# Tile-to-tile copies of keys and values moved to GpSimd, and the ternary FFN's clip done per quarter

**Profiler page.** One profiled execution on the slowest core, in us unless ns is written; L12 is line 12 of the kernel. 1 busy time (PEld: TensorE's weight loads), 2 busy tenths in 40 slices (PEclk: granted clock), 3 DMA queues, 4 the chain that ended last, 5 costly groups with the idle time before them and its releaser, 6 DMA issues.

```text
span 870.5 us, 13622 instructions
## 1 busy us (share of the span) xinstructions
PE 613.2 (70%) x3259; PEld 311.4 (36%) x3259; DVE 817.2 (94%) x1163; ACT 783.3 (90%) x1848; POOL 191.7 (22%) x249
## 2 busy tenths in 40 slices
PE   5789999999963666667666676666657566665664
PEld 4678788788741211212112121211212122121211
DVE  6799999989975999999999999999999999999996
ACT  3687787788766999999999999999999999999997
POOL 4733544554432011010101101011010101101010
PEclk9999999999995555555555555555555555555555
DMA  6000131130414000000000000000000000000000
GB/s 176 2 1 15 29 53 24 39 47 19 81 28 77 18 1 21 12 9 15 6 21 0 21 12 9 21 0 21 6 16 12 9 21 0 21 12 9 21 0 6
DMA packets 58190, 19.83 MB, mean 23 GB/s; under 512 B 48183, under 2 KB 57788, under 8 KB 58044
## 3 DMA queue, kind: packets, MB, share of 16 engines
q1 hardware_dynamic: 58172, 19.62, 10.7%
HBM read 13.84 MB, written 5.77 MB: 23 GB/s over the span
## 4 chain that ended last, share of the span: by engine, by line
ACT 49%; issue 28%; PE 9%; DVE 9%; DMA 2%; SPq 1%; POOL 1%; ACTq 1%; DVEq 0%; POOLq 0%
ACT ps L587 33%; ACT sp L569 10%; DVE lnm L870 4%; PE ps L1185 2%; PE ps L1214 2%; PE ps L1197 2%; ACT xkT L678 2%; DMA kst<-scr_k 1%; PE ps L1235 1%; ACT pTs L490 1%; DVE yTs L737 1%; PE ps L1229 1%; DVE st L709 1%; ACT vs L490 1%; ACT parts L648 1%
## 5 line engine op out<-in xcount | busy, mean ns | idle before, releaser
L870 DVE TENSOR_REDUCE lnm<-ps 128x1024 f32 (+1 forms) x512 | 586.8, 1214 | 11.3 <-PE ps L1235 11.2
L587 ACT ACTIVATE ps<-ps,lnm 128x1024 f32<-128x1024 f32 x512 | 557.6, 1091 | 11.7 <-DVE lnm L870 8.3
L1235 PE MATMUL ps<-kst,xnT 48*128 48x512 bf16 x1024 | 302.0, 602 | 179.8 <-ACT ps L587 170.5
L1235 PEld LDWEIGHTS ps<-kst,xnT 48*128 48x128 bf16 x1024 | 52.1, 102 | 410.1 <-ACT ps L587 375.2
L459 POOL TENSOR_TENSOR fT<-fT,lnm 128x32 f32<-128x32 f32 x16 | 3.9, 246 | 471.0 <-ACT ps L587 471.0
L587 ACT ACTIVATION_READ_ACCUMULATOR ps<-ps,lnm (+1 forms) x512 | 102.3, 200 | 0.0
L569 ACT ACTIVATE sp<-sp,z 128x128 f32<-128x128 f32 x256 | 99.0, 394 | 1.8 <-DVE z L849 1.6
L425 POOL TENSOR_TENSOR sp<-sp,z 128x512 f32<-128x512 f32 x64 | 65.3, 1041 | 109.7 <-DVE z L858 109.7
L1339 PE MATMUL ps<-xkT 128*128 128x128 f32 x128 | 39.1, 461 | 15.6 <-ACT ps L587 15.6
L569 ACT ACTIVATION_READ_ACCUMULATOR sp<-sp,z 128x1 f32 x256 | 49.4, 193 | 0.0
L342 POOL TENSOR_TENSOR fT<-fT,cst 128x16 f32<-128x16 f32 x15 | 43.6, 2908 | 1.2
(11 more groups left out here) (161 smaller groups left out, 653.1 us busy)
## 6 DMA issues: line engine op xcount, KB each, us to landing
xnT<-scr_q SPq DMA_DIRECT2D x64, 96.0 KB, 2.4
scr_k<-parts SPq DMA_DIRECT2D x16, 96.0 KB, 1.9
scr_q<-parts SPq DMA_DIRECT2D x16, 96.0 KB, 2.0
kst<-scr_k SPq DMA_DIRECT2D x4, 384.0 KB
xs<-in_L_attn_x SPq DMA_DIRECT2D x4, 256.0 KB, 3.2
biasm<-in_alibi SPq DMA_DIRECT2D x1, 1024.0 KB, 5.3
scr_q<-parts SPq DMA_DIRECT2D x16, 64.0 KB, 1.8
kst<-scr_k SPq DMA_DIRECT2D x4, 256.0 KB
```

Source lines behind the costliest of these rows:

```text
L587: act.activation(bank(b, 2), bank(b, 2), ACT.Exp, bias=col(lnm), accum_out=col(lz)).then_inc(l_slots, 1)
L870: dve.tensor_reduce(lnm[:, bass.ds(t, 1), i:i + 1].rearrange("p a b -> p (a b)"), bank(b, 2), AX.X, ALU.max, negate=True).then_inc(l_max, 1)
L1235: last = pe.matmul(ps[:, b + n, :], qst[r:r + ROWS, h, :], kst[r:r + ROWS, c, h, :], start=True, stop=True)
```

**Timings so far.**

| | before |
|---|---|
| median of 3 runs | 871.63 us (870.66 to 872.05) |
| profiled execution, its time | 872.31 us |
| its span | 870.5 us |
| busy over the span: PE, DVE, ACT, POOL | 70%, 94%, 90%, 22% |
| first layer, 80 to 240 us, of each 20 us: PE, DVE, ACT, POOL busy | 19.1, 18.3, 15.8, 9.4 us |
| granted TensorE clock in that stretch | 1.00 |

**Computes.**

```python
xn = layernorm(x)                                  # eps 1e-5
q  = rmsnorm(xn @ wq.T, q_norm_w)                  # 16 heads of 64
k  = rmsnorm(xn @ wk.T, k_norm_w)                  # 4 heads of 64
v  = xn @ wv.T
scores = q k / 8 + slope * (j - i)                 # keys j with i-64 <= j <= i only
y  = softmax(scores) v @ wo.T
# ternary FFN on the same xn
xf    = layernorm(xn, eps=1e-3) * ln_gamma + ln_beta
beta  = mean(|w|);  w_q = clip(round(w / (beta + 1e-5)), -1, 1)
gamma = max(|xf|)                                  # over all tokens
f  = (clip(xf * 128 / gamma, -128+1e-5, 128-1e-5) @ w_q) * gamma * beta / 128
x  = x + y + f
```

```python
xn = layernorm(x)
x  = x + attention(xn, w_in, b_in, w_out, b_out) + relu(xn @ W1[e] + b1[e]) @ W2[e] + b2[e]
```

**Patch.** GpSimd copies the former tile's last block of keys (`kb_copied`) after the first half of the normalization, and that of values (`vb_copied`) at the end of its step. VectorE clips the FFN's input in place in `xfT`, a quarter at a time, and GpSimd copies each tile's piece into `ffx` (`ffx_copied`). `ffx` has one slot for each of two tiles instead of two.

```diff
--- before.py
+++ after.py
@@ -114,7 +114,7 @@
         ks = sb("ks", [P, 2, 2, 2, P])
         vs = sb("vs", [P, 2, 2, 2 * C])
         win = sb("win", [C, 2, P])
-        ffx = sb("ffx", [C, 2, 2, P])
+        ffx = sb("ffx", [C, 2, P])
         sp = sb("sp", [P, 2, 16, P])
         z0 = sb("z0", [P, 2, 3, 16])
         pTs = sb("pTs", [P, 2, 8, P])
@@ -165,6 +165,7 @@
         gmax_pe, xscp_ready, wo_ready, bin_ready = (
             sem("gmax_pe"), sem("xscp_ready"), sem("wo_ready"), sem("bin_ready"))
         win_ready, ffx_ready = sem("win_ready"), sem("ffx_ready")
+        kb_copied, vb_copied, ffx_copied = sem("kb_copied"), sem("vb_copied"), sem("ffx_copied")
         q_done, kv_done = sem("q_done"), sem("kv_done")
         q_copied, v_copied, k_copied = sem("q_copied"), sem("v_copied"), sem("k_copied")
         scores_done, bias_added, nmax_ready, exp_done = (
@@ -416,6 +417,13 @@
                     power(rstd3[:, u:u + 1], mv3[:, u, 1:2], 0, 1).then_inc(rstd_ready, 1)
                 if has(t, -1) and (not isinstance(t, int) or t + 1 < T):
                     window(t + 1, v)
+                if has(t, 1):
+
+                    pool.wait_ge(ffx_ready, 1 if isinstance(t, int) and t < NQ else NQ)
+                    if later(t, 2):
+                        pool.wait_ge(x1_done, t - 2)
+                    pool.tensor_tensor(ffx[:, v, :], xfT[:, tok(t - 1)], cst[:, 3:4].broadcast_to([P, P]),
+                                       ALU.add).then_inc(ffx_copied, 1)
 
                 def normalize(h):
 
@@ -428,6 +436,11 @@
 
                 if has(t):
                     normalize(0)
+                if has(t, -1) and (not isinstance(t, int) or t + 1 < T):
+
+                    pool.wait_ge(k_copied, t + 2)
+                    pool.tensor_tensor(ks[:, v, :, 0, BLK:P], ks[:, u, :, 1, BLK:P],
+                                       cst[:, 3:4].unsqueeze(2).broadcast_to([P, 2, BLK]), ALU.add).then_inc(kb_copied, 1)
                 if has(t, 2):
 
                     pool.wait_ge(rem_ready, t - 1)
@@ -438,6 +451,13 @@
                                        ALU.subtract).then_inc(split_ready, 1)
                 if has(t):
                     normalize(1)
+                if has(t, -1) and (not isinstance(t, int) or t + 1 < T):
+
+                    pool.wait_ge(v_copied, t + 2)
+                    pool.wait_ge(probs_ready, t * 4 + 4)
+                    pool.tensor_tensor(vs[BLK:P, v, 0, :], vs[BLK:P, u, 1, :],
+                                       cst[BLK:P, 3:4].broadcast_to([BLK, 2 * C]), ALU.add).then_inc(vb_copied, 1)
+                    pool.wait_ge(vb_copied, t + 1)
 
             for t in range(4):
                 step(t, t % 2)
@@ -599,15 +619,9 @@
                     act.wait_ge(kv_done, t + 1)
                     if later(t, 1):
                         act.wait_ge(y_done, (t - 1) * 2)
-
-
+                        act.wait_ge(vb_copied, t - 1)
                     act.activation(vs[:, u, 1, :], ps[:, 3, 0:2 * C], ACT.Identity)
-                    own = act.activation(vs[0:BLK, u, 0, :], ps[0:BLK, 3, 0:2 * C], ACT.Identity)
-                    if later(t):
-                        act.wait_ge(v_copied, t)
-                        copy(vs[BLK:P, u, 0, :], vs[BLK:P, v, 1, :], v_copied)
-                    else:
-                        own.then_inc(v_copied, 1)
+                    copy(vs[0:BLK, u, 0, :], ps[0:BLK, 3, 0:2 * C], v_copied)
                 if isinstance(t, int) and t == 0:
                     over_rms_T(1)
                     over_rms_T(2)
@@ -811,15 +825,12 @@
                 dve.wait_ge(gmax_pe, 1)
                 dve.tensor_reduce(fsc[0:1, 6:7], ps[0:1, 7, 0:P], AX.X, ALU.max).then_inc(gmax_ready, 1)
 
-            def ffn_input(t, u):
-
-                if later(t, 1):
-                    dve.wait_ge(x1_done, t - 1)
-                dve.tensor_scalar(ffx[:, u, 0, :], xfT[:, tok(t)], fsc[:, 8:9], LIM, ALU.mult,
-                                  ALU.min).then_inc(ffx_step, 1)
-                dve.wait_ge(ffx_step, t + 1)
-                dve.tensor_scalar(ffx[:, u, 1, :], ffx[:, u, 0, :], -LIM, fsc[:, 9:10], ALU.max,
-                                  ALU.mult).then_inc(ffx_ready, 1)
+            def ffn_input(c):
+
+                xc = xfT[:, c * QUART:(c + 1) * QUART]
+                dve.tensor_scalar(xc, xc, fsc[:, 8:9], LIM, ALU.mult, ALU.min).then_inc(ffx_step, 1)
+                dve.wait_ge(ffx_step, c + 1)
+                dve.tensor_scalar(xc, xc, -LIM, fsc[:, 9:10], ALU.max, ALU.mult).then_inc(ffx_ready, 1)
 
             def add_bias(t, u, h):
 
@@ -895,19 +906,15 @@
                     dve.wait_ge(q_done, t + 1)
                     if later(t, 1):
                         dve.wait_ge(scores_done, (t - 1) * 2)
+                        dve.wait_ge(kb_copied, t - 1)
                     dve.tensor_copy(qs[:, u].rearrange("p a b -> p (a b)"), bank(0, 2)).then_inc(q_copied, 1)
                     dve.wait_ge(kv_done, t + 1)
 
                     kv = ps[:, 2, 0:2 * P].rearrange("p (j n) -> p j n", j=2)
                     dve.tensor_copy(ks[:, u, :, 1, :], kv)
-                    own = dve.tensor_copy(ks[:, u, :, 0, 0:BLK], kv[:, :, 0:BLK])
-                    if later(t):
-                        dve.wait_ge(k_copied, t)
-                        dve.tensor_copy(ks[:, u, :, 0, BLK:P], ks[:, v, :, 1, BLK:P]).then_inc(k_copied, 1)
-                    else:
-                        own.then_inc(k_copied, 1)
-                if has(t, 1) and not (isinstance(t, int) and t == 1):
-                    ffn_input(t - 1, v)
+                    dve.tensor_copy(ks[:, u, :, 0, 0:BLK], kv[:, :, 0:BLK]).then_inc(k_copied, 1)
+                if isinstance(t, int) and 2 <= t < NQ:
+                    ffn_input(t - 1)
                 if has(t, 1):
                     reciprocal(t - 1, v, 1)
                 if has(t, 2):
@@ -965,7 +972,7 @@
                     dve.tensor_reduce(fsc[:, 5:6], fsc[:, 1:5], AX.X, ALU.max).then_inc(amax_ready, 1)
                 if isinstance(t, int) and t == 1:
                     ffn_scales()
-                    ffn_input(0, 0)
+                    ffn_input(0)
                 early(t, T, 4)
                 early(t, T + 1, 7)
                 if has(t, 2):
@@ -977,6 +984,8 @@
                         last = dve.scalar_tensor_tensor(rem[:, u, i], ps[:, 7, (i + 1) * P:(i + 2) * P],
                                                         binT[:, i:i + 1], parts[:, u, 0, i], ALU.add, ALU.subtract)
                     last.then_inc(rem_ready, 1)
+                if isinstance(t, int) and t == NQ - 1:
+                    ffn_input(NQ - 1)
                 if has(t):
                     reciprocal(t, u, 0)
 
@@ -1176,6 +1185,8 @@
 
                 pe.wait_ge(q_copied, t + 1)
                 pe.wait_ge(k_copied, t + 1)
+                if later(t):
+                    pe.wait_ge(kb_copied, t)
                 if h:
                     pe.wait_ge(v_copied, t + 1)
                 for b in range(2):
@@ -1200,6 +1211,8 @@
             def values(t, u, h):
                 pe.wait_ge(pTa_copied, t * 2 + h + 1)
                 pe.wait_ge(pTd_copied, t * 2 + h + 1)
+                if later(t):
+                    pe.wait_ge(vb_copied, t)
                 if h:
                     pe.wait_ge(ya_copied, t + 1)
                 elif later(t):
@@ -1220,14 +1233,14 @@
             def project_out(t, u):
                 pe.wait_ge(ya_copied, t + 1)
                 pe.wait_ge(yd_copied, t + 1)
-                pe.wait_ge(ffx_ready, t + 1)
+                pe.wait_ge(ffx_copied, t + 1)
                 if later(t):
                     pe.wait_ge(rem_ready, t)
                 elif isinstance(t, int):
                     pe.wait_ge(tern_step, 6)
                 for j in range(CH):
                     pe.matmul(ps[:, 7, 0:C], yTs[:, u, j, :], woT[:, j, :], start=(j == 0), stop=False)
-                pe.matmul(ps[:, 7, 0:C], ffx[:, u, 1, :], tern[:], start=False, stop=True).then_inc(x1_done, 1)
+                pe.matmul(ps[:, 7, 0:C], ffx[:, u, :], tern[:], start=False, stop=True).then_inc(x1_done, 1)
 
             def score_half(turn, b):
                 h, c = turn
```

**Estimate beforehand.** The prediction took a loop through all engines to set the first layer's 12.9 us tile. Fourteen tiles at 1.0 us, plus wide clips, less lighter first tiles, gave +14.5 us: 886 us, 8 times in 10 between 877 and 893.

**Outcome.** Change in run time: +1.8%.

The changed kernel takes 887.48 us (median of 4 runs, 886.4 to 887.89) against 871.84 us before (4 runs, 870.66 to 872.11). The ratio is 1.0179, 95% interval 1.0166 to 1.0191: slower by 15.6 us. The executions profiled were the fastest of the four after and the slowest of the four before, so their times differ by 14.1 us only.

A forecast was written before the change was run, and what follows sets the result against it.

The forecast's parts named there:

- The value copy with its waits is 0.8 us more before rstd: GpSimd, between second normalization and rstd: the 256-wide value copy, about 0.6 us, and two waits add 0.8 us.
- The key copy delays the second normalization by 0.3 us: GpSimd, first layer: the key copy, 0.4 us, goes ahead of the bf16 pieces; the second normalization starts 0.3 us later.
- VectorE stands idle until rstd, and the row maximum and the exponentials move by 1.0 us: VectorE's order puts the normalized tile before copy and row maximum, so late rstd starts the exponentials 1.0 us later.
- The 0.41 us saved on ScalarE end no wait: ScalarE, first layer: taking off the 0.41 us copy of old values no longer ends a wait.
- The other way that the prediction named: Value copy short or covered, rstd in time: 0.41 us off each of 15 tiles, 6 us, about 865.5 us; faster 0.08.
- Fourteen tiles, and +0.5 us for start and end: Tiles 2 to 15 at 1.0 us each, +14 us; eight wide clips add 1 to 2, lighter first tiles return about 1.

**Why the prediction was right.**

The predicted 886 us (877 to 893) was 1.5 us below the 887.48 us measured, and the course of it was the one foreseen: a copy put on GpSimd ahead of an operation for which VectorE waits makes every tile of the first layer longer. Some terms were mis-sized and cancelled; that the sum came so close is partly luck. GpSimd normalizes a tile's probabilities in two halves, and "the second normalization" is the second half.

- **The main cause, shown:** on GpSimd the copy of the former tile's values stood ahead of rstd, the power that VectorE needs for the normalized tile. Moved behind rstd, with all else as changed, the kernel took 875.01 us instead of 887.48. Alone in the kernel before, in its place ahead of rstd, it took 884.37 us against 872.13.
- **"The value copy with its waits is 0.8 us more before rstd":** it was 0.97 us, from the second normalization's start to rstd 2.97 us (mean of 3.14 and 2.80) instead of 2.00. The 0.61 us of the copy were as estimated from the 256-wide bf16 piece. In one of the two tiles it was 0.80 us; missing was that in every other tile the wait for the copy's own end takes 0.41 us and not 0.08.
- **"The key copy delays the second normalization by 0.3 us":** mis-sized, it was half of that. Counted from the reciprocal of the first half, the second normalization started 3.97 and 3.91 us later before (164.44 to 168.41, 177.38 to 181.29), and 4.19 and 3.97 us after (173.47 to 177.66, 187.71 to 191.68): 0.14 us more in the mean. Alone the key copy gave 872.78 us against 872.13, no measurable difference.
- **"VectorE stands idle until rstd, and the row maximum and the exponentials move by 1.0 us":** the idle time was 1.83 and 1.31 us in two tiles, and the tile grew from 12.91 to 13.97 us, 1.06 us. That the delay went through VectorE's order is shown for more than half of it by the kernel in which VectorE copies probabilities before it waits for rstd: 878.98 us instead of 887.48. The Trainium skill, "Perfetto Trace Analysis", section "Per-engine timelines", says that "ACT/DVE/GPSIMD are strict FIFO"; the trace agrees, as the row maximum's scores with bias were ready at about 179.6 us and it began at 182.32, behind the waiting tile.
- **"The 0.41 us saved on ScalarE end no wait":** held while the value copy was ahead of rstd; the kernel with it alone was 12.2 us slower. Put behind rstd, the move seems to pay half of the copy's length: with the FFN part alone (the clips done a quarter at a time, each tile's piece copied by GpSimd) a tile took 12.73 us and the kernel 870.49 us; with the value copy on GpSimd behind rstd besides, 12.53 us and 869.56. The two were timed on different chips, and the intervals of their ratios, 0.9974 to 0.9994 and 0.9962 to 0.9982, overlap. The other way that the prediction named, 0.41 us off each tile and 865.5 us, was reached by no kernel.
- **"Fourteen tiles, and +0.5 us for start and end":** it was 13 tile intervals and 13.8 us, +1.45 us at the start (tile 2 came 0.76 us late with the FFN part alone, whose wide clips stand there on VectorE, and 0.50 us late with the value copy alone), and -1.0 us in the last two steps without a value copy. Four of the eight wide clips fall into the first of the 13 intervals, which grew by 1.65 us (12.68 to 14.33); the other twelve grew by 1.01 us in the mean. The predicted +0.5 us had the clips and a gain of lighter first tiles, and nothing for the last steps; that +1.45 and -1.0 come near it is luck. By the traces the whole is 14.2 us, by the medians 15.6.
- **What the prediction did not see:** the parts are not additive. Alone the value copy gave +12.2 us, the key copy no measurable change (+0.6 by the medians), the FFN part -1.6: 11.2 us together, against 15.6 measured. The FFN part gained as VectorE gave its reciprocal sooner, and GpSimd could start the second normalization 3.31 us behind the first. With the key copy ahead of it GpSimd is not free before 3.68 us. With the value copy behind rstd, the key copy put back on VectorE took the kernel from 875.01 to 869.56 us; the second normalization came 0.46 us sooner behind the first in the mean, and the tile took 12.53 us instead of 12.98. How the rest of the 15.6 us splits between these waits was not measured.

**What to carry to other kernels.**

An engine that is busy less than half of the time is not free: an operation put on it can delay what stands behind it in its order. Before moving work there, find the operation behind it for which a busier engine waits, and put the moved one after that, into the idle time; here 12.5 us hung on this. A move that shows no loss alone can still take away the gain of another, so read again which wait ends last once both are in.

**What the runs showed of the hardware.**

- A wait of GpSimd for its own last instruction cost little inside the loop's body and more at its turn. From the value copy's end to rstd it was 0.41 us in one tile (180.39 to 180.80) and 0.08 us in the next (194.40 to 194.48), and likewise in the kernel with the value copy alone. The 0.41 us tiles are those at the end of the two-tile loop body; where GpSimd enters the loop it was 0.26 us (96.66 to 96.92), and where it leaves it 0.23 us (236.26 to 236.49). VectorE too stood idle 0.48 us, with no releaser named, before its first copy (174.15) behind that turn. That the branch is the reason is likely and was not tested.
- VectorE's clips and GpSimd's instructions lengthened each other. In the kernel before, the two 128-wide clips took 0.28 and 0.29 us at 63.99 and 64.30, when GpSimd was idle until 64.78. At 179.70 and 180.39, each 0.04 us after a GpSimd instruction had begun, they took 0.65 and 0.72 us. At 167.34 the first clip began 0.07 us ahead of GpSimd's and took 0.27 us, and GpSimd's took 0.73 us instead of 0.67. In the changed kernel the 512-wide clips took 0.49 and 0.48 us at 61.30 and 61.82, with GpSimd idle, and 0.83 and 0.50 us at 77.36 and 78.22, with it at work; there GpSimd's key copy took 0.58 us instead of 0.40 and its first bf16 piece 0.79 instead of 0.61. So beside GpSimd's work two clips four times as wide took no longer, 1.33 us against 1.37, but part of the price was GpSimd's. The Trainium skill, "Advanced Engine Details and Errata", section "VectorE Performance Modes", says that VectorE's second SBUF port is shared with GpSimd, so that two-port instructions and GpSimd's interfere; these rows agree, though no run shows by itself that the clips were two-port ones.
